# Attention inside an adaptive-norm layer: two heads with one key tile a step, and the softmax denominators as products of their own

## The edit

Two heads a step, denominators by half segment.

A step is now one key tile for both heads of the pair. Head one's keys and queries lie in partitions 0 to 63 and head two's in 64 to 127, as the projection leaves them, so the copies across the halves are gone. `pv` has two products, one head's values into each half of bank 6, which is summed over a whole segment. The denominators are summed by `dn` over eight steps at once: 16 products with 32 columns of ones, four to a partition quarter of bank 7, and they stand ahead of the two value products in the first round of the next half segment. VectorE transposes that bank, adds the two halves of a segment (`denominators`), and `normalise` adds the two quarters of each head first. Exponentials have 11 buffers in place of 7. Two key units move from the loop to the stage ahead of it; the other units, the modulation sums, the gate rows, the load and scaling of Wo and the ternary weights get new places and buffers; wq and qT have one buffer in place of two.

```diff
-    kA = sb("kA", [128, NP, 1024], BF16, 32)
-    kB = sb("kB", [128, NP, 1024], BF16, 48)
+    kall = sb("kall", [128, NP, S], BF16, 32)
...
-    pr = sb("pr", [128, 7, 1024], BF16, 104)
+    prs = [sb(f"pr{i}", [128, 1024], BF16, 104 + 2 * i if i < 7 else (124, 128, 134, 72, 138)[i - 7])
+           for i in range(NR + 1)]
...
-    FX[0], FX[1], FY[1], FX[2] = ("K", 1, 0), ("K", 1, 1), ("K", 1, 2), ("K", 1, 3)
-    for h in range(3, 27):
-        FX[h] = ("K", (h + 5) // 4, (h + 5) % 4)
+    FX[0], FX[1] = ("K", 1, 0), ("K", 1, 1)
+    for h in range(2, 26):
+        FX[h] = ("K", (h + 6) // 4, (h + 6) % 4)
     for g in range(2, 32):
-        FY[2 * g - 2] = ("Q", g, 0)
+        FY[2 * g - 3] = ("Q", g, 0)
...
     for n in range(32):
-        h = n if n < 16 else 22 + (n - 16) // 2 if n < 26 else 27 + (n - 26) // 3
+        h = 3 * n // 4
         MODS.setdefault(h, []).append(n)
-    PART = (5, 2, 4, 3)
+    PART = (2, 5, 4, 3)
+    MACC = (macc0, macc1, cb1, sbr)
...
-            def move_q(g):
-                sy.dma_start(q_sw[hi, g % 2, :], q_st[lo, g % 2, :]).then_inc(d_swq[g % 2], 16)
-                sy.dma_start(q_sw[lo, g % 2, :], q_st[hi, g % 2, :]).then_inc(d_swq[g % 2], 16)
...
-            def head_out(b):
-                o, dst = (b // 2) % 2, (lo, hi)[b % 2]
-                v.wait_ge(s_pv, 8 * b + 8)
-                v.tensor_copy(ot[dst, o, :], PS[lo, 6, :])
-                v.transpose(rt[dst, o, :], PS[hi, 6, :]).then_inc(s_o, 1)
+            def head_out(n):
+                v.wait_ge(s_pv, 16 * n + 16)
+                v.tensor_copy(ot[:, :], PS[:, 6, :]).then_inc(s_o, 1)
+            def denominators(a):
+                v.wait_ge(s_fp, done("D", a))
+                v.transpose(rt[:, 0, :], PS[:, 7, :]).then_inc(s_fe, 1)
+                v.drain()
+                if a % 2 == 0:
+                    v.tensor_copy(dsum[:, :], rt[:, 0, 0:512:32])
+                else:
+                    v.tensor_tensor(dsum[:, :], dsum[:, :], rt[:, 0, 0:512:32], ALU.add)
             def normalise(n):
...
-                v.reciprocal(ru[:, :], rt[:, n % 2, 0:512:32])
+                for q in (0, 32, 64, 96):
+                    v.tensor_copy(dsw[q:q + 32, :], dsum[q ^ 32:(q ^ 32) + 32, :])
+                v.drain()
+                v.tensor_tensor(dsw[:, :], dsum[:, :], dsw[:, :], ALU.add)
+                v.drain()
+                v.reciprocal(ru[:, :], dsw[:, :])
...
             for b in range(4):
                 t.wait_ge(s_x2, b + 1)
...
-                for j in range(2 if b < 2 else 1):
+                for j in range(2):
+                    w = wk[:, j, :, :] if j == 0 or b > 1 else wq
                     for k in range(FC):
-                        ins = t.matmul(PS[:, j, :], (wk, wq)[j][:, 0, k, :], x2T[:, b, k, :],
+                        ins = t.matmul(PS[:, j, :], w[:, k, :], x2T[:, b, k, :],
                                        start=(k == 0), stop=(k == FC - 1))
...
             def qk(s):
-                g, hd, j = s // 16, (s // 8) % 2, s % 8
-                p, n, b = seg(g)[0], g % 2, 2 * (s % 3)
+                g, j, b = s // 16, s % 16, 2 * (s % 3)
+                p, n = seg(g)[0], g % 2
...
-                t.matmul(PS[:, b, :], ke, qe, start=True, stop=True)
-                t.matmul(PS[:, b + 1, :], ko, qo, start=True, stop=True,
-                         tile_position=(64, 0)).then_inc(s_qk, 1)
+                t.matmul(PS[:, b, :], kall[0:64, p, e], q_st[0:64, n, :], start=True, stop=True)
+                t.matmul(PS[:, b + 1, :], kall[64:128, p, e], q_st[64:128, n, :],
+                         start=True, stop=True, tile_position=(64, 0)).then_inc(s_qk, 1)
             def pv(s):
-                p, hd, j = seg(s // 16)[0], (s // 8) % 2, s % 8
-                for h in range(2):
-                    c = slice(512 * h, 512 * h + 512)
-                    a, z = (j == 0 and h == 0), (j == 7 and h == 1)
-                    t.matmul(PS[0:64, 6, :], vv[:, j + 8 * h, 2 * p + hd, :], pr[:, s % 7, c],
-                             start=a, stop=z)
-                    ins = t.matmul(PS[64:128, 6, :], onesb[:, 0:64], pr[:, s % 7, c],
-                                   start=a, stop=z)
-                ins.then_inc(s_pv, 1)
+                p, j = seg(s // 16)[0], s % 16
+                t.matmul(PS[0:64, 6, :], vv[:, j, 2 * p, :], pr(s)[:, 0:512],
+                         start=(j == 0), stop=(j == 15))
+                t.matmul(PS[64:128, 6, :], vv[:, j, 2 * p + 1, :], pr(s)[:, 512:1024],
+                         start=(j == 0), stop=(j == 15)).then_inc(s_pv, 1)
+            def dn(a):
+                t.wait_ge(s_fe, done("D", a) - 1)
+                for r in range(4):
+                    for q in range(4):
+                        c = slice(512 * (q // 2), 512 * (q // 2) + 512)
+                        ins = t.matmul(PS[32 * q:32 * q + 32, 7, :], onesb[:, 0:32],
+                                       pr(8 * a + 2 * r + q % 2)[:, c],
+                                       start=(r == 0), stop=(r == 3))
+                ins.then_inc(s_fp, 1)
...
                     else:
+                        dn(h - 1)
                         pv(8 * h - 2)
                         pv(8 * h - 1)
-                    fill(h, 0, range(0, 3))
                 elif b == 1:
-                    fill(h, 0, range(3, 5))
                     norm(h)
-                    fill(h, 0, range(5, 8))
+                    fill(h, 0, range(0, 8))
                 elif b == 2:
-                    if h >= 1:
-                        t.wait_ge(s_o, h)
+                    if h >= 2 and h % 2 == 0:
+                        t.wait_ge(s_o, h // 2)
...
             pv(NS - 2)
             pv(NS - 1)
+            dn(63)
```

More of the change, by code:

```diff
@@ L134, in build_nc @@
     nrm = small("nrm", [128, 1], F32)
+    ksv = small("ksv", [128, 1], F32)
+    ksw = small("ksw", [128, 1], F32)
+    kx = small("kx", [128, 3], F32)
+    dsum = small("dsum", [128, 16], F32)
+    dsw = small("dsw", [128, 16], F32)
     mk = small("mk", [128, 8], F32)
@@ L147, in build_nc, with pr @@
     rsc = small("rsc", [128, NT], F32)
-    assert cur[0] <= 206.75 * KB, cur[0] / KB
+    assert cur[0] <= 206.8125 * KB, cur[0] / KB
     PS = nc.psum_tensor("PS", [128, 8, 512], F32).__enter__()
+    def pr(s):
+        return prs[s % NR + (s % NR == 10 and s >= 208)]
     def bank2(a):
@@ L164, in build_nc @@
     d_t = [sem(f"d_t{i}") for i in range(3)]
-    d_q = [sem(f"d_q{i}") for i in range(2)]
+    d_q = sem("d_q")
     d_k = [sem(f"d_k{i}") for i in range(2)]
     d_v = [sem(f"d_v{i}") for i in range(2)]
-    d_k0, d_kk = sem("d_kpre"), sem("d_kk")
-    d_swq = [sem(f"d_swq{i}") for i in range(2)]
     d_m = [sem(f"d_m{i}") for i in range(2)]
@@ L173, in build_nc @@
     d_xr = [sem(f"d_xr{i}") for i in range(4)]
-    d_qt = [sem(f"d_qt{i}") for i in range(2)]
+    d_qt = sem("d_qt")
     d_qf = [sem(f"d_qf{i}") for i in range(4)]
@@ L209, in build_nc @@
     FX, FY = {}, {}
-    FX[0], FX[1], FY[1], FX[2] = ("K", 1, 0), ("K", 1, 1), ("K", 1, 2), ("K", 1, 3)
-    for h in range(3, 27):
-        FX[h] = ("K", (h + 5) // 4, (h + 5) % 4)
+    FX[0], FX[1] = ("K", 1, 0), ("K", 1, 1)
+    for h in range(2, 26):
+        FX[h] = ("K", (h + 6) // 4, (h + 6) % 4)
     for g in range(2, 32):
-        FY[2 * g - 2] = ("Q", g, 0)
-    for n, h in enumerate((0, 3, 5, 7, 9, 11, 13, 15)):
-        FY[h] = ("V", 8 + n, 0)
+        FY[2 * g - 3] = ("Q", g, 0)
+    for i in range(8, 16):
+        FY[2 * i - 16] = ("V", i, 0)
@@ L217, in build_nc @@
     for m in range(1, 6):
[L218 to L230, removed]
@@ L231, in build_nc @@
-    for (tab, h), u in zip(tslots, tunits):
-        if u:
-            tab[h] = u
+        FY[14 + 2 * m] = ("S", m, 0)
+    FX[26], FY[26], FX[27], FX[28] = ("S", 6, 0), ("S", 7, 0), ("S", 8, 0), ("S", 9, 0)
+    t0, fb, nw, nf = {}, {}, 0, 0
+    for at in range(62, 128):
+        tab, h = (FX, FY)[at % 2], at // 2
+        if h in tab:
+            continue
+        i, k = nf // 2, nw // 2
+        if nf < 24 and (nf % 2 or (t0.get(i, 999) + (5 if i < 9 else 4) <= at
+                                   and fb.get(i - 1, 0) + 1 + at % 2 <= at)):
+            tab[h] = ("F", i, nf % 2)
+            fb[i] = at
+            nf += 1
+        elif nw < 24 and (nw < 16 or at >= 98) and (
+                nw % 2 or ((k < 4 or fb.get(k - 4, 999) + 3 <= at) and k - 3 <= i)):
+            tab[h] = ("W", k, nw % 2)
+            if nw % 2:
+                t0[k] = max(at + 1, t0.get(k - 1, -9) + 3)
+            nw += 1
@@ L234, in build_nc @@
+    assert (nw, nf) == (24, 24)
+    TAIL = {((t0[i] + n) // 2, (t0[i] + n) % 2): (n + 1, i) for i in range(12) for n in range(3)}
     IDX, PLACE = {}, {}
-    for h in range(64):
-        for tab, pos in ((FX, 0), (FY, 1)):
-            if h in tab:
+    for h in range(65):
+        for pos in (-1, 0, 1):
+            u = ("D", h - 1, 0) if pos < 0 else (FX, FY)[pos].get(h)
+            if u and u[1] >= 0:
```

(166 more changed lines are left out.)

153 lines of the change are left out of this document (75 added, 78 removed).

## The computation

```python
# x: [8, 2048, 1024] float32; 16 heads of 64
mod = (silu(c) @ wmod).reshape(8, 6, 1, 1024)
sa, ca, ga, sb, cb, gb = (mod[:, i] for i in range(6))
ga, gb = (sign(g) * maximum(abs(g), 0.25) for g in (ga, gb))
h = layernorm(x) * (1 + ca) + sa
h = layernorm(h) * ln_gamma + ln_beta
q, k, v = (heads(h @ w) for w in (Wq, Wk, Wv))
weights = softmax(q @ k.T / 8)                # 2048 x 2048 for each of 16 heads
x = x + ga * (merge(weights @ v) @ Wo)
h = layernorm(x) * (1 + cb) + sb
s = 127 / maximum(max(abs(h), -1), 1e-5)
hq = clip(round(h * s), -128, 127) / s
x = x + gb * (hq @ (ternary_weight * weight_scale).T + bias)
```

## The kernel as it stood

| | before |
|---|---|
| time, median of 3 runs | 893.47 us (893.41 to 893.55) |
| the profiled execution's own time | 892.2 us |
| its span, slowest core | 890.6 us |
| TensorE matmul busy | 763.5 us (86%), 4,512 products |
| ScalarE busy | 616.9 us (69%) |
| VectorE busy | 560.1 us (63%) |
| GpSimd busy | 194.1 us (22%) |
| first and last start of an exponential | 149.2 us, 831.2 us |
| mean granted TensorE clock | 0.951 |

### Profiler output for the unedited kernel

The page is one execution under the profiler, slowest core; times in us unless marked ns, Lnnn a source line. Parts: engine busy times, 40 slices in busy tenths (PEclk is TensorE's granted clock), DMA queues, the critical chain, the costliest instruction groups (busy, mean ns, idle before and its releaser), DMA issues.

```text
span 890.6 us, 14448 instructions; the slowest of 8 cores (881.8 to 890.6 us)
## 1 busy us (share of the span) xinstructions
PE 763.5 (86%) x4512; PEld 259.3 (29%) x4512; DVE 560.1 (63%) x998; ACT 616.9 (69%) x652; POOL 194.1 (22%) x232
## 2 busy tenths in 40 slices
PE   0931988999999999998757958999999999999855
PEld 0410433333333333332212312333333333333322
DVE  6276733466666666688783757676666667656374
ACT  1044874888888888888647656888888888888432
POOL 1120010101110101111463233233233233321031
PEclk9975999999999999999979888999999999999997
DMA  8999272525252413164556343333144333423113
GB/s 232 320 267 119 54 119 60 113 69 93 66 97 87 91 42 48 28 151 124 162 165 172 48 66 42 77 78 77 21 83 77 78 70 55 83 44 113 48 25 118
DMA packets 104459, 86.42 MB, mean 97 GB/s; under 512 B 80448, under 2 KB 90688, under 8 KB 104384
## 3 DMA queue, kind: packets, MB, share of 16 engines
q0 software_dynamic: 45104, 45.63, 25.5%
q1 hardware_dynamic: 59280, 39.87, 17.6%
HBM read 68.69 MB, written 8.39 MB: 87 GB/s over the span
## 4 chain that ended last, share of the span: by engine, by line
PE 69%; DVE 10%; DMA 8%; issue 6%; ACT 2%; POOL 1%; SPq 1%; DVEq 1%; ACTq 0%; POOLq 0%
PE PS L1079 23%; PE PS L1024 23%; PE PS L1015 13%; PE PS L950 3%; DMA x2T<-yr 3%; DMA wst<-wmod 3%; DMA wtf<-tern 2%; PE PS L963 2%; PE PS L973 1%; PE PS L1094 1%; PE PS L1164 1%; DVE rt L733 1%; DVE x2T L643 1%; DVE ot L732 1%; POOL wop L448 1%
## 5 line engine op out<-in xcount | busy, mean ns | idle before, releaser
L574 ACT ACTIVATE pr<-PS,negB 128x1024 bf16<-128x1024 f32 x512 | 537.9, 1111 | 148.6 <-PE PS L1016 132.8
L1024 PE MATMUL PS<-pr,vv 128*64 128x512 bf16 x1024 | 261.0, 388 | 7.4 <-DVE rt L733 7.4
L1026 PE MATMUL PS<-pr,onesb 128*64 128x512 bf16 x1024 | 261.1, 388 | 0.0
L1024 PEld LDWEIGHTS PS<-pr,vv 128*64 128x64 bf16 x1024 | 98.0, 110 | 158.5 <-issue 94.4
L1026 PEld LDWEIGHTS PS<-pr,onesb 128*64 128x64 bf16 x1024 | 98.0, 110 | 0.0
L732 DVE COPY ot<-PS 64x512 f32<-64x512 f32 x64 | 43.7, 683 | 70.4 <-PE PS L1026 70.1
L1015 PE MATMUL PS<-q_st,kA 64*128 64x512 bf16 x256 | 76.9, 380 | 3.6 <-ACT pr L574 3.2
L1015 PE MATMUL PS<-q_sw,kB 64*128 64x512 bf16 x256 | 78.3, 387 | 0.4 <-ACT pr L574 0.4
L1016 PE MATMUL PS<-q_st,kA 64*128 64x512 bf16 x256 | 78.4, 387 | 0.0
L1016 PE MATMUL PS<-q_sw,kB 64*128 64x512 bf16 x256 | 77.3, 381 | 0.0
L401 POOL TENSOR_TENSOR gsq<-gpr,halfc 128x1 f32<-128x1 f32 x32 | 18.6, 581 | 204.8 <-DVE gpr L705 204.5
(11 more groups left out here) (156 smaller groups left out, 957.6 us busy)
## 6 DMA issues: line engine op xcount, KB each, us to landing
wst<-wmod POOLq DMA_DIRECT2D x32, 512.0 KB, 4.7
wst<-wmod SPq DMA_DIRECT2D x16, 512.0 KB, 19.9
x<-x POOLq DMA_DIRECT2D x16, 512.0 KB, 5.3
out<-x SPq DMA_DIRECT2D x16, 512.0 KB, 2.9
wq<-wq POOLq DMA_DIRECT2D x24, 256.0 KB, 5.8
xt<-x SPq DMA_DIRECT2D x8, 512.0 KB, 12.0
xt<-x POOLq DMA_DIRECT2D x8, 512.0 KB, 10.1
q_sw<-q_st SPq DMA_DIRECT2D x64, 64.0 KB, 2.3
```

The lines of the kernel that those rows point to most:

```text
L574: a.activation(pr[:, s % 7, :], bank2(2 * (s % 3)), AF.Exp, bias=negB[:, c:c + 1], scale=0.125).then_inc(s_exp, 1)
L1024: t.matmul(PS[0:64, 6, :], vv[:, j + 8 * h, 2 * p + hd, :], pr[:, s % 7, c], start=a, stop=z)
L1026: ins = t.matmul(PS[64:128, 6, :], onesb[:, 0:64], pr[:, s % 7, c], start=a, stop=z)
```

## Forecast, written ahead of the run

The prediction took TensorE to set the attention loop's pace, busy 99.66 of 100 us. From 893.5 us it took 34 (half segments) and 14 (middle) and added 4 (small terms): 849 us, range 820 to 877.

## Timing with the edit

The edit cost 6.2% of the run time.

| | before | after |
|---|---|---|
| time, median | 893.51 us | 948.7 us |
| ratio to before | | 1.0615 (95%: 1.0597 to 1.0633) |
| the profiled execution's span | 890.6 us | 947.5 us |
| first exponential starts | 149.2 us | 152.8 us |
| mean granted TensorE clock, that core | 0.951 | 0.926 |

The kernel became 55 us slower. One of the four executions of the last experiment fell into the chip's slower state, in which the cores of one die show a lower granted clock, and its time is the median of the other three.

A forecast was written before the change was run, and what follows sets the result against it.

The forecast's parts named there:

- TensorE's work would shrink: Attention loop, per eight steps: paired value products and four slots of narrow products save 0.88 us, minus 0.2 us for changes.
- The way that was named to a slower kernel: Denominators' four narrow products run one after the other: 3.5 us per half segment, not 0.9; about 985 us; slower: chance 0.10.
- eight steps would come to 9.2 us: Attention loop: half a segment falls from 9.88 to 9.2 us on TensorE, still above ScalarE's 8.48.
- some 50 of 64 half segments would run at TensorE's pace: Attention loop: some 50 half segments gain 0.68 us each, 34 us in all.
- ScalarE's 8.48 us: Attention loop: ScalarE alone would need 8 x 1.06 = 8.48 us for the exponentials of eight steps.
- sharing bank 7 would only hold the gain below the full count: Attention loop: bank 7 serves denominators and fills in turn, keeping the gain below the full count; no size given.
- the middle, 400 to 600 us, would give back 14 us: Middle of the loop: modulation, gates and ternary work spread differently, only every second half ending a bank; 14 us back.
- The small terms: Two more key units ahead of the loop add 3 us; a longer last normalisation adds 1 us.

The follow-up runs named there:

- the last experiment: Changed kernel with TensorE not waiting for the denominators' read, value products and bank 6's copy first, and normalise without the new addition: 851.8 us, 0.952 times before.

## Afterwards

### Why the prediction was wrong

The main cause of the slowdown: TensorE and, behind it, ScalarE wait for VectorE. The change takes time off TensorE (busy for 733.0 us after 763.5, with 4,512 products in both) but makes it hand bank 7 to VectorE up to three times a half segment instead of twice, and puts the new hand-over, the denominators', in front of the fill and so in front of the next scores. VectorE reads that bank only when its own program gets there. With TensorE's wait for that read taken away, the value products and the copy of bank 6 put ahead of the denominators, and the new addition of the normalisation left out, all three together, the kernel took 851.8 us (0.952 times before); as changed, it takes 948.7 us (1.0615). TensorE's products are the same in both.

- **That TensorE's work would shrink: held.** Forecast were four slots of 0.22 us for the sixteen narrow products, 0.88 us. The next kind of work started 0.97 us after they did. The way that was named to a slower kernel, that narrow products run one after the other, did not happen: the kernel became slower by another one. The Trainium skill, "TensorEngine Tiling (Array Packing)", Key Properties, says that different tiles can execute weight loads and products in parallel; the trace agrees, with 16 products in 1.05 us.
- **That eight steps would come to 9.2 us and some 50 of 64 half segments would run at TensorE's pace: the step that failed.** Only 15 of the 63 half segments that the trace marks took 9.6 us or less. In the first stage of the loop (half segments 1 to 15) the odd ones took 9.15 us, as forecast, but the even ones 11.93, against 10.20 before; in the last stage of the loop (half segments 36 to 63) the even ones took 10.76 and the odd ones 12.07, against 9.95 and 9.93. The sum compared TensorE with ScalarE's 8.48 us and left VectorE out, which had been busy for 67 us of 100. But busy time isn't the length of a chain. In one even half segment the chain ran on VectorE from 301.79 to 312.23 us: 0.72 us for the transposition of the denominators, 0.70 for bank 6, 1.1 of waiting for the norms' products, 0.70 for their maximum, 1.8 for the guard's small operations, 1.2 for the keys, 3.3 for the normalisation and 0.69 for the values that had to leave bank 7 before the next denominators. Taking the new addition of the normalisation away, 1.0 us of that, made the even half segments of the first stage 1.04 us shorter and the kernel 37 us faster; reordering, so that bank 6 is copied beside the denominators' products, made them 1.5 us shorter and the kernel 26 us faster, with all work kept.
- **That sharing bank 7 would only hold the gain below the full count: wrong in kind.** It was named and not priced. TensorE waited 38.1 us for the transposition out of that bank, in 17 waits, up to 4.8 us each. With that wait alone taken away, VectorE's work unchanged, the kernel took 919.2 us (1.0249), 33 us less, and the odd half segments late in the loop fell from 12.07 to 10.82 us. The Trainium skill, "TensorEngine Tiling (Array Packing)", PSUM Bottleneck, says that tiling speeds up TensorE but not the evacuation of PSUM, which after a fourfold speedup may become the bottleneck; the trace agrees, with those 38.1 us of waiting for the read of a bank and VectorE's share of the chain at 30% after 10%.
- **That the middle, 400 to 600 us, would give back 14 us: did not hold in sum.** The half segments that lay there before, 24 to 40, took 206.6 us before and 207.0 after. 28 to 35 came out 12 us shorter, the others there longer by as much. Over the whole loop 16 to 27, where the modulation sums, gates and their evacuations now stand, got 23 us longer, and 36 to 63, with the projection and feed-forward, 41 us. With the three edits together 24 to 40 took 172.1 us.
- **The small terms held.** The first exponential starts 3.6 us later (3 forecast), and what follows the loop is 2 us longer (1 forecast).
- **What else the traces show.** TensorE waits 11.9 us for two transposed blocks of the feed-forward, placed right behind their quantisation. Such waits stay in every run (10.6 to 15.4 us), and with the three edits together the two half segments in which they stand (the 57th and 61st) took 16.35 and 16.52 us where most odd ones took 9.1: that is a cost of the new places of the units. In the changed kernel GpSimd's additions also run beside VectorE's second normalisation, whose scaling takes 25.6 us in sum, 15.3 before, and as much as 25.6 or more in every run; what that costs the kernel was not measured. TensorE's lower mean clock, 0.926 after 0.951, goes with the waits: with the three edits together it was 0.947, with the same products. How much of the loss is the clock's alone was not measured.

The three edits gained 33, 26 and 37 us alone, 96 in sum, and 98 together. Reading the denominators earlier on VectorE, all work kept, gave 941.3 us (1.0537, interval 1.0443 to 1.063), not told apart from the changed kernel: it shortened the odd half segments from 16 to 27 by 1.28 us and lengthened the first odd ones by 0.59.

### What to carry to other kernels

When a change takes work off the busiest engine, write down for every shared PSUM bank who must read it before the next write, and add up the whole round trip of the in-order engine that does the reading, with its other work in front: an engine busy 67% of the time can be the longest chain. A new hand-over belongs behind the products that feed the other engines, not in front of them: that order was worth 26 us here. And an average over half segments would have hidden that in the first stage odd ones were as fast as forecast and even ones 2.7 us slower; compare the stages and the parities before the sums.

### What the runs showed of the hardware that had not been expected

A wait cost more than its length, because the granted TensorE clock fell with it. Busy time of after in a late half segment (bounds, length, engines, then the granted clock, DMA share and GB/s):

```profile
782.00:785.00 3.00, 0.00 (x0) 0.00 (x0) 2.62 (x7) 2.13 (x3) 1.42 (x2) 0.83 0.00 0
785.00:789.00 4.00, 3.85 (x10) 1.15 (x12) 0.58 (x2) 0.00 (x0) 1.49 (x2) 0.50 0.26 51
...
791.00:795.00 4.00, 3.81 (x24) 1.06 (x22) 3.82 (x2) 2.90 (x4) 2.35 (x1) 1.00 0.02 4
```

After 3.15 us without a product the granted clock was 0.50, that is 1.2 GHz, for the next 4 us, and the eight fills took 3.57 us; at full clock eight took 1.90 us (at 304.31 us). So a wait of 3.15 us cost 1.7 us more in the fill alone.

VectorE's operations got longer beside GpSimd's. The same scaling in the second normalisation, before and after (sum in us, mean ns), and one of its executions after:

```profile
L856 DVE SCALAR_TENSOR_TENSOR hr<-hr,r,sbr 128x1024 f32<-128x1024 f32 x12 | 15.3, 1277 | 0.0
...
L863 DVE SCALAR_TENSOR_TENSOR hr<-hr,r,sbr 128x1024 f32<-128x1024 f32 x12 | 25.6, 2132 | 1.4 <-DVE hr L858 1.3
...
554.22 2.33 POOL L455 TENSOR_TENSOR x<-x,gbias 128x1024 f32<-128x1024 f32 x1 [6.45 <-DVE hr L858]
554.25 3.39 DVE L863 SCALAR_TENSOR_TENSOR hr<-hr,r,sbr 128x1024 f32<-128x1024 f32 x1 [0.18 <-DVE hr L858]
```

Of the twelve executions after, seven took 1.27 or 1.28 us. The five that overlap GpSimd's addition (L455) took 3.04 to 3.41 us: each ended 1.1 us after that addition, whether it had started 0.03 or 0.38 us behind its start. A small copy of 32x16 in the normalisation takes 0.17 us (the median of 128); the longest, from 478.73 us on, took 5.47 us and ended 0.04 us after two of GpSimd's scalings of Wo. No run moves the two engines' work apart, so this is read from the traces alone.
